# Quantising one unit's attention values before the router's gates instead of between two chunks' gating

## What was changed

One call on VectorE moves. The values of the last but one unit are quantised directly after the last unit's sums and before the router's gates; before, this stood after the gating of chunk 1 of the experts' first tile.

```diff
                 inv_sum(LAST)
+                quant_values(LAST.before())
                 gate_in(0)
                 gate_top(0)
                 gate_out(0)
...
                         if t is not None:
                             gated(t, c)
-                        if first and (t.off, c) == (0, 1):
-                            quant_values(LAST.before())
                         if first and (t.off, c) == (0, 3):
                             quant_values(LAST)
```

## The computation

```python
catq = _div_clamp_fp8(cat, proj_smooth)      # clip, bfloat16, 8-bit float and back
x = _layernorm(x + catq @ wproj * scales)    # second sublayer ends
probs = softmax(x @ gate_w.T); top_p, top_i = top_k(probs, 2)
h = silu(x @ fc1[e].T) * (x @ fc2[e].T)      # for each expert e
y = sum_e combine[:, e] * (h @ proj[e].T)
y = y + sigmoid(x @ shared_gate_w.T) * shared
x = _layernorm(x + y)
```

## Where the time went without the edit

| | |
|---|---|
| median of 3 runs | 840.08 us (838.67 to 840.98) |
| profiled execution | 839.44 us, span 837.7 us |
| TensorE (PE) busy | 714.3 us, 85% |
| VectorE (DVE) busy | 663.0 us, 79% |
| ScalarE (ACT) busy | 516.0 us, 62% |
| GpSimd (POOL) busy | 394.3 us, 47% |
| PE's wait before chunk 2 of the first tile | 3.34 us, ended by `gated` at 675.92 us |
| PE's wait before chunk 4 of the first tile | 1.88 us, ended by `gated` at 682.64 us |
| first silu of the experts | 674.55 us, after its table load (1.28 us) |

### Profiler output for the unedited kernel

The page is one execution under the profiler, slowest core; times in us unless marked ns, Lnnn a source line. Parts: engine busy times, 40 slices in busy tenths (PEclk is TensorE's granted clock), DMA queues, the critical chain, the costliest instruction groups (busy, mean ns, idle before and its releaser), DMA issues.

```text
span 837.7 us, 19162 instructions
## 1 busy us (share of the span) xinstructions
PE 714.3 (85%) x6950; PEld 478.1 (57%) x6950; DVE 663.0 (79%) x1275; ACT 516.0 (62%) x1531; POOL 394.3 (47%) x433
## 2 busy tenths in 40 slices
PE   3699788899597953787789999999999869999996
PEld 1255355566274742444556666666666547777775
DVE  5979789699878886599999999999999984544343
ACT  4499665666159738767668778777778532422221
POOL 1944364336545466777645555556555661000000
PEclk9999899999778985899999999999999899999999
DMA  6021101510583400333300000000003000000000
GB/s 212 9 70 20 36 11 20 99 24 12 116 269 74 131 27 0 101 102 120 139 2 1 2 0 0 0 0 0 2 2 108 2 0 2 13 8 7 6 7 13
DMA packets 59271, 36.98 MB, mean 44 GB/s; under 512 B 41184, under 2 KB 50240, under 8 KB 59200
## 3 DMA queue, kind: packets, MB, share of 16 engines
q1 hardware_dynamic: 59200, 36.03, 15.3%
HBM read 30.99 MB, written 5.03 MB: 43 GB/s over the span
## 4 chain that ended last, share of the span: by engine, by line
PE 33%; DVE 14%; ACT 6%; issue 4%; POOL 2%; DVEq 0%; ACTq 0%; POOLq 0%
PE scb L1964 3%; PE pv L1984 3%; PE ptb L2091 3%; PE vb L1939 3%; PE ptb L1991 3%; PE pjC L1939 3%; ACT qT L2164 3%; PE scb L2091 3%; PE pjB L1939 2%; ACT kT L2164 2%; PE pjA L2066 2%; PE pjC L2066 2%; PE ptb L1974 2%; PE vb L2066 2%; PE pjB L2066 2%
## 5 line engine op out<-in xcount | busy, mean ns | idle before, releaser
L2294 POOL TENSOR_TENSOR rq<-rq,mhalf 128x4 f32<-128x4 f32 x96 | 110.9, 1155 | 7.5
L1232 POOL TENSOR_TENSOR acc<-acc,far 128x488 f32<-128x488 f32 x54 | 57.9, 1074 | 90.7 <-DVE acc L1397 90.6
L1397 DVE SCALAR_TENSOR_TENSOR acc<-ring,cw,acc 128x504 f32<-128x504 f32 x108 | 79.0, 733 | 16.8 <-ACT far L1016 15.5
L2312 POOL TENSOR_TENSOR sc<-sc,rc 128x512 f32<-128x512 f32 x32 | 33.4, 1043 | 76.3 <-DVE rc L2402 76.3
L723 PE MATMUL ring<-region 128*128 128x512 f16 (+1 forms) x156 | 52.7, 352 | 19.0 <-DVE acc L1397 15.4
L1015 ACT ACTIVATE acc<-ring,cw 128x512 f32<-128x512 f32 x54 | 36.9, 684 | 44.4 <-PE ring L725 43.5
L2342 POOL TENSOR_TENSOR gs_xq<-gs_xq,spare 128x1 f32<-128x1 f32 x8 | 1.5, 191 | 125.0 <-DVE gs_xq L2549 125.0
L724 PE MATMUL ring<-region 128*128 128x512 f16 (+1 forms) x156 | 52.8, 351 | 0.0
L725 PE MATMUL ring<-region 128*128 128x512 f16 (+1 forms) x156 | 52.7, 351 | 0.0
L2164 ACT ACTIVATE qT<-pjA,prm 128x512 f32<-128x512 f32 x32 | 24.9, 778 | 38.0 <-PE pjA L1953 38.0
L1964 PEld LDWEIGHTS scb<-kT,qT 128*64 128x64 f32 x1024 | 32.5, 138 | 24.5 <-ACT kT L2164 21.1
(11 more groups left out here) (363 smaller groups left out, 2285.4 us busy)
## 6 DMA issues: line engine op xcount, KB each, us to landing
region<-in_w SPq DMA_DIRECT2D x8, 512.0 KB, 4.8
region<-in_wproj SPq DMA_DIRECT2D x8, 512.0 KB, 4.6
region<-in_wu SPq DMA_DIRECT2D x4, 704.0 KB, 6.3
gs_xq<-in_w SPq DMA_DIRECT2D x4, 640.0 KB, 4.6
kq<-in_w SPq DMA_DIRECT2D x4, 512.0 KB, 6.9
region<-in_wd SPq DMA_DIRECT2D x4, 512.0 KB, 5.6
ud_dram<-region SPq DMA_DIRECT2D x48, 32.0 KB, 1.7
Ue<-ud_dram SPq DMA_DIRECT2D x3, 512.0 KB, 3.6
```

The costliest lines, as they stand in the source:

```text
L1232: pool.tensor_tensor(a[:, :, 3:], a[:, :, 3:], f[:, :, 0:T - 3], ALU.add).then_inc(summed, 1)
L1397: i = v.scalar_tensor_tensor(dst, src, cw[:, c, 3 - tap:4 - tap], dst, ALU.mult, ALU.add)
L2294: pool.tensor_tensor(rq[:, c], rq[:, c], mhalf[:], ALU.pow).then_inc(rq_done.sem, 1)
```

## Measured

Slower: a run takes 0.65% more time than it did.

The changed kernel took 845.06 us (median of 16 runs, 841.16 to 851.63), the kernel before 840.20 us in the same comparison: a ratio of 1.0065, 95% interval 1.0045 to 1.0085. That is slower by 0.65%, some 5.5 us by the ratio (the medians lie 4.86 us apart), and above the range I gave. The changed kernel's runs spread further than those of before: four of the sixteen took 850.4 to 851.6 us at a mean granted clock of 0.930 to 0.934, where the other twelve had 0.939 to 0.949. None of the four was profiled, so what lengthened them stays open. The profile shows a run of 844.35 us, span 842.6 us against 837.7.

The account below looks back on a forecast made before the run. The prediction took a handover among VectorE's gates, ScalarE's exponentials and silu, and TensorE's bank filling as the bound. It summed 1.7 us paid and 2.2 returned to half a microsecond gained: 839.5 us, range 837.6 to 842.4.

Parts of the forecast that it names:

- the quantising ahead of the gates: On VectorE, the moved quantising was to take 3.99 us, as undisturbed in an earlier unit, instead of 5.49 behind chunk 1.
- the gates would start 4 to 4.5 us later: On VectorE, the gates were to start at about 670.2, behind the moved quantising.
- their end would about meet the first silu: The gates' last operation on VectorE, 1.89 us long, moved 4 us later, was to end about when ScalarE's first silu does.
- the first gating would come 1.7 us later: The first gating on VectorE was to move from 675.15 to some 676.9.
- The sum: Delay ahead of the first gating against time returned behind it: paid 1.7 us, returned 2.2, half a microsecond gained.
- the 1.89 us: Length of the gates' last operation on VectorE, begun at 671.78; taken to move 4 us later with its length kept.
- ScalarE's slack: ScalarE's 2.44 us wait for TensorE before its copy at 670.44; copy and first silu were to move only about 1.7 us.
- The net of the sum: Half a microsecond gained over the handover, kept by TensorE, the limit from 688 on.
- 1.7 us paid ahead of the first gating: The part of the gates' delay that was to reach the first gating, the rest being absorbed.
- 2.2 us returned behind it: Chunks 2 and 3 were no longer to wait for quantising; chunk 3 gated at about 682.6, where it ended at 683.1.
- the way to about 843 us: TensorE's wait before chunk 2 grows to about 5 us, its clock falls to 0.50, 3.6 us of matmuls double; slower: 0.17.
- a gate operation held up: Other way to about 843 us: a gate operation is held up on VectorE; chance of slower 0.17.

## Afterwards

### Why the prediction was wrong

**The main cause.** The passage is the stretch from VectorE's reciprocal of the last attention unit's softmax sums to TensorE's first matmul of the experts' second tile. The change put the quantising, and the gates behind it, beside GpSimd's splitting of the down weights, which runs there without a pause, and GpSimd's operations held VectorE's up on the path to the experts' first gating. After the change seven VectorE operations there were longer by 6.7 us in sum: three of the quantising by 0.70, 0.72 and 0.72 us, four of the gates by 1.10, 0.79, 1.92 and 0.75 us. With the split left out, none of them was longer, and the change cost nothing: 838.80 us with the new order, 838.38 us with the old. With the split the same change cost 0.65%, 845.06 us against 840.20.

**What I summed, and what it measured.** I put the quantising ahead of the gates at 3.99 us, its undisturbed length, so that the gates would start 4 to 4.5 us later; it took 6.13. I let the gates move without growing; they grew from 7.62 to 9.61 us. I concluded that their end would about meet the first silu, and that the first gating would come 1.7 us later. This is the step that failed. Counted from the last sums' reciprocal, the gating came 6.05 us later, 15.90 us instead of 9.85, and it waited for the gates alone, the silu having ended 4.1 us before. The 6.05 us are the 6.13 of quantising and the 1.99 by which the gates grew, less 0.63 us that VectorE had spent ahead of the gates, mostly waiting for the router's scores from TensorE, and less 1.44 us by which the gating had waited for the silu.

The sum also had two slips in itself. It forgot that wait ahead of the gates: without the split the new order starts them 4.12 us after the reciprocal and the old order 0.75, so they move by 3.4 us and not by 4 to 4.5. And 4 us behind the end of the last gate operation, at 673.67 us, is 677.7, a microsecond after the silu that I had it meet (675.01 and 1.7 more).

**Why the row before misled.** In the kernel before, GpSimd held VectorE up as well: the quantising took 5.49 us there instead of 4.0, and two operations of the gates together 2.55 us too long (1.05 instead of 0.22, and 1.89 instead of 0.17). The timelines of VectorE and of GpSimd before the change show the first of the two, the wait ahead of the gates, and the two subtractions of the split:

```profile
666.05 0.22 DVE L2478 TENSOR_SCALAR gs_xq<-scb 128x63 f32<-128x63 f32 x1 [0.55 <-PE scb L2053]
...
666.56 1.05 DVE L2481 TENSOR_TENSOR gs_xq<-gs_xq 128x56 f32<-128x56 f32 x1
```

```profile
665.41 2.13 POOL L2327 TENSOR_TENSOR region<-region 128x1024 f16<-128x1024 f32 x1
...
671.52 2.13 POOL L2327 TENSOR_TENSOR region<-region 128x1024 f16<-128x1024 f32 x1
```

The first ended at 667.61 where the subtraction ended at 667.54, the second, from 671.78, at 673.67 where the next subtraction ended at 673.65. Without the split the same two took 0.22 and 0.17 us in the old order. Some of that was hidden: the first gating waited for the silu, 1.48 us longer than for the gates. I read the 1.89 us as a length that moves along with the operation. It was a wait for the end of a GpSimd operation, and in another place the operations meet other ones.

**What was right, and what was luck.** ScalarE's slack did absorb most of the delay on its side: its copy of the transposed scores moved, counted from the reciprocal, from 5.14 to 7.25 us, 2.1 us, where I had said 1.7, and the silu after it was not what the gating waited for. The net of the sum, half a microsecond gained, is close to what happens where nothing holds VectorE up: without the split the passage is 0.82 us shorter with the new order than with the old, 20.20 us against 21.02. But that is luck, as neither of its terms came out there. I had 1.7 us paid ahead of the first gating and 2.2 us returned behind it. Without the split nothing is paid, the gating coming 9.85 us after the reciprocal in both orders, and 0.82 us is returned. With the split and the clock kept, 1.97 us is returned, near my 2.2, but 6.05 us is paid.

**The clock, a second cost behind the first.** I had named it as the way to about 843 us, or else a gate operation held up. Both came, one through the other: TensorE stood idle for 10.75 us before chunk 2, the granted clock fell to 0.50, its lower level of 1.2 GHz, and chunks 2 and 3 took 6.5 us (680.42 to 686.90) where they take 3.7 at 2.4 GHz. With TensorE kept busy through the lull by matmuls that nobody reads, the passage became 2.40 us shorter (26.58 instead of 28.98 us), but the kernel was still slower than before, at 843.50 us. Without the split the lull was 3.31 us and the clock did not fall. So the lost clock ate what the freed place between the chunks gave back: from the first gating to the second tile's first matmul it took 12.63 us before, 13.08 after, and 10.66 with the clock kept. The bill of the 6.50 us is therefore 6.05 us of later gating, 1.97 us returned, 2.42 us of lost clock. It is read from one execution of each kernel, and the last two terms are some 0.3 us too small if the idle matmuls, which ran that far into chunk 2's time, put off all that followed by as much.

**Who shares what.** The Trainium skill, page "SBUF — State Buffer", section "Who interferes with whom", says that VectorE and GpSimd share one pair of SBUF ports: a VectorE instruction with two SBUF inputs contends with a GpSimd instruction that reads SBUF, and a copy, cast or tensor-scalar in a two-port mode is fully blocked while GpSimd has the pair. The trace agrees beside the split's subtraction: the product L2489 took 1.32 us instead of 0.22 and ended 0.07 us after it, while the reduction L2487 with its one input took 0.21 us beside the same subtraction. Beside the split's scaling it agrees only in part: the difference L404, with two SBUF inputs, ran there in its usual 0.69 us.

### What to carry to other kernels

Before an operation is moved on VectorE, read what GpSimd does in the stretch where it will land, and in the stretch where everything behind it will land; a length measured beside an idle GpSimd is no price for it. An operation many times longer than others of its shape is a wait, and the wait does not move along with the operation: look whose end it shares, as five here ended 0.02 to 0.07 us after one of GpSimd's. Whatever is put in front of a serial chain that feeds TensorE also lengthens TensorE's lull, and in the executions profiled here a lull of 10.75 us cost another 2.4 us of clock where one of 3.3 us in the same place had cost none.

### What I had not expected of the hardware

How much of a short chain can be lost: the gates are operations of 0.1 to 0.6 us, 5.06 us in all, and GpSimd's split made them 9.61 us. One comparison over 56 elements per partition (L2503), 0.21 us by itself, took 2.13 us because it began 0.13 us after a subtraction of 2.19 us; the one before it, begun 0.01 us ahead of that subtraction, took 0.22.

Beside the split's other operation, the scaling L2326, the picture is mixed. L404, with two SBUF inputs, ran in its usual 0.69 us beside the scaling from 667.57 to 670.54, while L403 just ahead of it took 1.41. The cast L2500 was held until 0.05 us past the end of the scaling in the kernel after, but took 0.19 us beside one in the kernel before (at 670.36, the scaling from 668.65 to 671.43). The sum L2504 was held to 0.97 us beside the one from 677.74, and yet ended 1.7 us before it. In which part of that operation GpSimd holds VectorE up, these runs don't show.

TensorE's clock behind a short lull differed from execution to execution. Ahead of chunk 0 TensorE waited 2.00 us in the kernel before and 2.01 us after the change; from 666 to 668 us the granted clock was 0.50 in the first and 1.00 in the second. The change doesn't account for it, as the changed kernel with the idle matmuls, which stand behind that place, waited 1.98 us and had 0.50 again. These runs don't show what decided it.
